# One half of the tokens routed to experts inside the attention before, the other between expert tiles

## The edit

The first half's normalisation, transposes (step U), logits (L) and counts (C) become steps of the last batch of the cross attention, and its scatter and its reload, the load of the experts' weights (4 MB) and the first three weight copies stand in the cross attention's block. In the mixture's block the second half's norm, logits, picks and slots are placed behind the first tiles, and its scatter behind the 7th scatter of results. The ring of weights has 4 buffers in place of 3, the results 30 in place of 4 and the output banks are 3 in place of 2. The 34 products that only kept TensorE busy in the mixture's block are gone. The box features' sines move into the cross attention's block, the product of their size sums from GpSimd to VectorE (behind tile 19), and the next norm is cut into pieces behind tiles 24 to 26. Some buffers now share memory with others that are dead by then.

```diff
         eng.wait_ge(self.ready, self.marked[item])
+ROUTE_AT = {2: "U", 4: "L", 6: "C"}
 def narrow_plan(kinds):
@@ -785,6 +788,8 @@
                 plan.append(("A", b + 2, n - 5))
             if b + 1 < B and n == NG * KB - 1:
                 plan.append(("M", b + 1, 1))
+            if b == B - 1 and kinds == 2 and n in ROUTE_AT:
+                plan.append((ROUTE_AT[n], b))
     plan += late
     return plan + [("T", B - 1, 0), ("T", B - 1, 1)]
...
+        elif kind == "U":
+            norm_tensor(pe, k, norm_sems(k, "moe"), 0, bank)
+        elif kind == "L":
+            mm = route_logits_tensor(pe, k, norm_sems(k, "moe"), 0, bank)
+        elif kind == "C":
+            mm = route_counts_tensor(pe, k, m, 0, bank)
...
+            if m and item == ("X", B - 1, 0, 1):
+                norm_z_scalar(act, k, norm_sems(k, "moe"), 0)
+            elif m and item == ("X", B - 1, 2, 0):
+                route_rows_scalar(act, k, m, norm_sems(k, "moe"), 0)
+            elif m and item == ("X", B - 1, NG - 1, KB - 1):
+                route_odds_scalar(act, m, 0)
             if item == ("X", 0, 1, 1):
                 split_scalar_high(act, n, s, "q", 1)
             elif item == ("X", 0, 2, 0) and kinds == 1:
...
+        elif kind == "U":
+            norm_zT_vector(dve, k, norm_sems(k, "moe"), ring.place(item))
+        elif kind == "L":
+            ins = route_logits_vector(dve, k, m, bank)
+        elif kind == "C":
+            ins = route_counts_vector(dve, k, m, bank)
         elif kind == "O":
...
+        elif kind == "L":
+            ring.wait_read(dve, item)
+            route_pick_vector(dve, k, m, 0, 0)
+            route_pick_vector(dve, k, m, 0, 1)
+        elif kind == "C":
+            ring.wait_read(dve, item)
+            route_slots_vector(dve, k, m, 0)
+            route_shares_vector(dve, k, m, 0)
+            route_owners_vector(dve, k, m, 0)
+        elif item == (("M", B - 1, 1) if m else ("T", B - 2, KB - 1)):
             ring.wait_read(dve, ("O", B // 2 - 1, KB - 1))
             norm_ahead(dve, k, next_sublayer)
+            if m:
+                norm_z_vector(dve, k, norm_sems(k, next_sublayer), 0)
+                route_targets_vector(dve, k, m)
...
         block = ctx.enter_context(nc.Block())
+        @block.sync
+        def _(sp):
+            s.slots.wait_ready(sp, ("A", B - 1, KB - 1))
+            sp.dma_start(m.experts[:, :], ins["experts"]).then_inc(m.experts_loaded, 16)
+            load_slots(sp, k, m, 0)
+        @block.gpsimd
+        def _(pool):
+            pool.memset(m.ones[:, :], 1.0).then_inc(m.mask_ones, 1)
+            pool.wait_ge(k.slots_cleared, 32)
+            route_scatter_pool(pool, k, m, 0)
         @block.vector
         def _(dve):
@@ -1227,7 +1283,10 @@
             add_bias_vector(dve, k, n, s, "q", 2, 0)
             split_vector_rest(dve, n, s, "q", 0)
             split_vector_low(dve, n, s, "q", 0)
-            narrow_vector(dve, k, n, s, 2, second_half, second_sums, "moe")
+            narrow_vector(dve, k, n, s, 2, second_half, second_sums, "moe", m)
+            dve.wait_ge(m.experts_loaded, 16)
+            for j in range(WEIGHT_RING - 1):
+                copy_weights(dve, m, j)
...
+            act.activation(m.below[:, :], k.const[:, CONST_AT["below"]], ACT.Copy).then_inc(m.mask_ones, 1)
+            narrow_scalar(act, k, n, s, 2, HD ** -0.5, None, m)
+            box_sine_scalar(act, k, box, 0)
+            box_square_scalar(act, box, 0)
+            box_size_sine_scalar(act, box)
             project_scalar(act, k, s)
...
 LOADS = (slice(0, 1), slice(1, 3), slice(3, 7), slice(7, HALF_TILES))
-ROUTE_BANKS = (3, 4)
+ROUTE_BANK = 0
 CHUNK_BANK = 2
 HIDDEN_BANKS = (3, 4, 5)
-OUT_BANKS = (6, 7)
-WEIGHT_RING = 3
-OUT_RING = 4
+OUT_BANKS = (6, 7, 1)
+WEIGHT_RING = 4
 UP_TO_NEXT = 0.5 - 1 / (2 * P)
...
+def copy_weights(dve, m, j):
+    if j >= WEIGHT_RING:
+        dve.wait_ge(m.expert_ready, j - WEIGHT_RING + 1)
+    column = dve.value_load(m.weight_at[0:1, j:j + 1], min_val=0, max_val=(E - 1) * 2 * F)
+    dve.tensor_copy(m.w[j % WEIGHT_RING][:, :], m.experts[:, bass.ds(column, 2 * F)]).then_inc(m.w_copied, 1)
...
         def sb(name, shape, dt=F32):
             return ctx.enter_context(nc.sbuf_tensor(name, shape, dt))
-        m = moe_buffers(nc, k, ctx)
-        w = sb("tile_weights", [P, WEIGHT_RING, 2 * F])
+        m.rows.append(sb("token_rows_late", [P, CHOICES, HT, ROW]))
+        m.w.append(sb(f"tile_weights_{WEIGHT_RING - 1}", [P, 2 * F]))
+        box.temp = sb("box_size_products", [P, 2, PER_BATCH])
+        m.slots.append(sb("slot_rows_late", [P, HALF_TILES, ROW]))
...
+        def slot_rows(j):
+            return m.slots[j // HALF_TILES][:, j % HALF_TILES, :]
         @block.sync
         def _(sp):
-            sp.dma_start(m.experts[:, :, :].rearrange("p e f -> p (e f)"), ins["experts"]).then_inc(m.experts_loaded, 16)
+            box_store_pairs(sp, k, box, 0)
+            load_slots(sp, k, m, 1)
             for i in range(2):
-                load_slots(sp, k, m, i)
-            box_store_pairs(sp, k, box, 0)
...
+                    box_store_sizes(sp, k, box)
+                sp.wait_ge(out_stored[i], 16 * HALF_TILES)
                 for c in range(CHOICES):
                     first = c * T + i * (T // 2)
...
-            pool.memset(m.ones[:, :], 1.0).then_inc(m.mask_ones, 1)
-            pool.wait_ge(k.slots_cleared, 32)
-            for i in range(2):
-                route_scatter_pool(pool, k, m, i)
             box_cosine_pool(pool, box, 0)
-            box_size_sums_pool(pool, k, box)
             for j in range(SLOT_TILES):
+                if j == ROUTED_BY:
+                    route_scatter_pool(pool, k, m, 1)
                 pool.wait_ge(weighted, j + 1)
-                pool.indirect_dma_start(k.expert_out, bass.IndirectOffsetOnAxis(m.slots[:, j, D:D + 1].bitcast(U32), 0),
-                                        y[:, j % OUT_RING, :], None).then_inc(out_stored[j % OUT_RING], 16)
+                pool.indirect_dma_start(k.expert_out, bass.IndirectOffsetOnAxis(slot_rows(j)[:, D:D + 1].bitcast(U32), 0),
+                                        y[:, j, :], None).then_inc(out_stored[j // HALF_TILES], 16)
         @block.vector
         def _(dve):
             step = Steps(dve, k)
-            norm_z_vector(dve, k, s, 0)
+            copy_weights(dve, m, WEIGHT_RING - 1)
             route_targets_vector(dve, k, m)
-            norm_zT_vector(dve, k, s)
             norm_vector_half(dve, k, s, 1)
-            for i in range(2):
-                route_pick_vector(dve, k, m, i)
-                route_slots_vector(dve, k, m, i)
-                route_shares_vector(dve, k, m, i)
-                route_owners_vector(dve, k, m, i)
-            def copy_weights(j):
-                if j >= WEIGHT_RING:
-                    dve.wait_ge(expert_ready, j - WEIGHT_RING + 1)
-                column = dve.value_load(m.weight_at[0:1, j:j + 1], min_val=0, max_val=(E - 1) * 2 * F)
-                flat = m.experts[:, :, :].rearrange("p e f -> p (e f)")
-                dve.tensor_copy(w[:, j % WEIGHT_RING, :], flat[:, bass.ds(column, 2 * F)]).then_inc(w_copied, 1)
             def add_half(i):
                 dve.wait_ge(out_loaded[i], 16 * CHOICES)
@@ -1526,36 +1594,37 @@
                 for c in range(CHOICES):
                     step(dve.tensor_tensor(k.x[:, of, :], k.x[:, of, :], back[:, c, of, :], ALU.add))
-            dve.wait_ge(m.experts_loaded, 16)
-            for j in range(WEIGHT_RING):
-                copy_weights(j)
             for j in range(SLOT_TILES):
-                dve.wait_ge(expert_ready, j + 1)
-                if j >= OUT_RING:
-                    dve.wait_ge(out_stored[j % OUT_RING], 16 * (j // OUT_RING))
-                dve.tensor_scalar(y[:, j % OUT_RING, :], k.ps[:, OUT_BANKS[j % 2], 0:D], m.slots[:, j, D + 1:D + 2], None,
+                dve.wait_ge(m.expert_ready, j + 1)
+                dve.tensor_scalar(y[:, j, :], k.ps[:, OUT_BANKS[j % len(OUT_BANKS)], 0:D], slot_rows(j)[:, D + 1:D + 2], None,
                                   ALU.mult).then_inc(weighted, 1)
                 if j + WEIGHT_RING < SLOT_TILES:
-                    copy_weights(j + WEIGHT_RING)
-                if j == SLOT_TILES - 5:
+                    copy_weights(dve, m, j + WEIGHT_RING)
+                if j == LOGITS_AFTER - 2:
+                    dve.wait_ge(m.logits_then_counts, 1)
+                    step(route_logits_vector(dve, k, m, ROUTE_BANK))
+                    route_pick_vector(dve, k, m, 1, 0)
+                elif j == LOGITS_AFTER - 1:
+                    route_pick_vector(dve, k, m, 1, 1)
+                elif j == COUNTS_AFTER - 1:
+                    dve.wait_ge(m.logits_then_counts, 2)
+                    step(route_counts_vector(dve, k, m, ROUTE_BANK))
+                    route_slots_vector(dve, k, m, 1)
+                    route_shares_vector(dve, k, m, 1)
```

(81 more changed lines are left out.)

114 lines of the change are left out of this document (68 added, 46 removed).

## What the kernel has to compute

```python
def _L0_ffn_ref(x, gate_w, w1, w2):
    TOP_K = 2
    E = gate_w.shape[-1]
    gate_probs = jax.nn.softmax(jnp.einsum('bnd,de->bne', x, gate_w), axis=-1)
    top_k_probs, top_k_idx = jax.lax.top_k(gate_probs, TOP_K)
    top_k_weights = top_k_probs / jnp.sum(top_k_probs, axis=-1, keepdims=True)
    comb = jnp.sum(jax.nn.one_hot(top_k_idx, E, dtype=x.dtype) * top_k_weights[..., None], axis=2)
    h = jax.nn.gelu(jnp.einsum('bnd,edf->benf', x, w1))
    expert_out = jnp.einsum('benf,efd->bend', h, w2)
    return jnp.einsum('bne,bend->bnd', comb, expert_out)
...
x = x + _L0_xattn_ref(_layernorm(x), ctx_1024, ctx_1024, ...)
x = x + _L0_ffn_ref(_layernorm(x), L0_ffn_gate_w, L0_ffn_w1, L0_ffn_w2)
x = x + _L1_attn_ref(_layernorm(x), ...)
```

## The kernel as it stood

| what | value |
|---|---|
| median of three runs | 649.14 us |
| the profiled execution's own time | 648.06 us |
| span of the profile | 646.3 us |
| TensorE busy | 516.1 us, 80% of the span |
| VectorE busy | 385.6 us, 60% |
| ScalarE busy | 265.0 us, 41% |
| GpSimd busy | 132.0 us, 20% |
| mean granted TensorE clock | 0.901 |
| 240 first matmuls of the tiles (L1606) | 35.9 us, mean 299 ns |
| 240 second matmuls of the tiles (L1615) | 33.2 us, mean 285 ns |
| 30 copies of tile weights (L1521) | 25.3 us, mean 843 ns |
| 30 scatters of tile results (L1499) | 29.5 us, mean 982 ns |

### Profiler output for the unedited kernel

One profiled execution on the slowest core, in us unless ns is written; L12 is line 12 of the kernel. 1 busy time (PEld: TensorE's weight loads), 2 busy tenths in 40 slices (PEclk: granted clock), 3 DMA queues, 4 the chain that ended last, 5 costly groups with the idle time before them and its releaser, 6 DMA issues. The chain is left out here.

```text
span 646.3 us, 11775 instructions
## 1 busy us (share of the span) xinstructions
PE 516.1 (80%) x4692; PEld 362.1 (56%) x4692; DVE 385.6 (60%) x846; ACT 265.0 (41%) x370; POOL 132.0 (20%) x135
## 2 busy tenths in 40 slices
PE   3965768886557999265679979699989999999884
PEld 3743425443426999243434546486668568667662
DVE  6376785866653556277688746637636653663644
ACT  2553544664513333034556656055236225323112
POOL 2680000000067444240000004705110600000000
PEclk9888677999567999776879999899999999999999
DMA  8200000000617221183000002003700510260001
GB/s 289 88 0 0 3 0 3 1 2 1 260 46 210 82 70 34 49 217 76 0 1 2 3 8 58 1 2 93 102 1 1 139 24 2 81 76 6 2 1 33
DMA packets 29001, 33.39 MB, mean 52 GB/s; under 512 B 3412, under 2 KB 25588, under 8 KB 28628
## 3 DMA queue, kind: packets, MB, share of 16 engines
q1 hardware_dynamic: 27188, 28.62, 17.2%
q0 software_dynamic: 1472, 3.03, 1.4%
q10 hardware_dynamic: 288, 1.00, 0.5%
HBM read 24.19 MB, written 10.44 MB: 54 GB/s over the span
## 5 line engine op out<-in xcount | busy, mean ns | idle before, releaser
L2113 DVE SCALAR_TENSOR_TENSOR box_e<-ps,box_e 128x512 f32<-128x512 f32 x64 | 41.0, 685 | 44.0 <-PE ps L1983 43.9
L2062 ACT ACTIVATE box_e<-ps 128x1024 f32<-128x1024 f32 x32 | 32.8, 1024 | 59.8 <-PE ps L1967 59.3
L1027 ACT ACTIVATE cross_e<-ps 128x1024 f32<-128x1024 f32 x32 | 32.6, 1024 | 30.1 <-PE ps L957 30.0
L2098 DVE TENSOR_REDUCE box_top<-ps 128x4 f32<-128x1024 f32 x32 | 38.4, 1215 | 9.1 <-PE ps L1951 8.7
L1027 ACT ACTIVATE rotary_e<-ps 128x1024 f32<-128x1024 f32 x32 | 32.8, 1024 | 26.6 <-PE ps L957 26.0
L1606 PE MATMUL ps<-slot_columns,tile_weights 128*128 128x128 f32 x240 | 35.9, 299 | 8.7 <-issue 8.6
L1116 DVE TENSOR_REDUCE cross_top<-ps 128x8 f32<-128x1024 f32 x32 | 37.7, 1221 | 6.7 <-PE ps L939 6.4
L1116 DVE TENSOR_REDUCE rotary_top<-ps 128x4 f32<-128x1024 f32 x32 | 37.9, 1220 | 5.7 <-PE ps L939 5.0
L2049 ACT ACTIVATE box_factors<-ps 128x512 f32<-128x512 f32 x16 | 9.6, 597 | 74.6 <-PE ps L2002 74.6
L1606 PEld LDWEIGHTS ps<-slot_columns,tile_weights 128*128 128x128 f32 x240 | 32.9, 213 | 9.2 <-issue 9.2
L1951 PE MATMUL ps<-box_k,box_q 64*128 64x256 f32 x256 | 35.5, 400 | 2.7 <-DVE box_top L2098 2.4
(11 more groups left out here) (300 smaller groups left out, 1084.6 us busy)
## 6 DMA issues: line engine op xcount, KB each, us to landing
expert_weights<-in_experts SPq DMA_DIRECT2D x1, 4096.0 KB, 13.0
box_pairs<-pair_features SPq DMA_DIRECT2D x64, 64.0 KB
pair_features<-late_box_feat SPq DMA_DIRECT2D x3, 1024.0 KB, 3.9
wide<-in_wide SPq DMA_DIRECT2D x4, 512.0 KB, 5.5
slots<-in_empty_slots SPq DMA_DIRECT2D x2, 975.0 KB, 11.5
late_box_rows<-in_box_rows SPq DMA_DIRECT2D x3, 512.0 KB, 5.0
box_pairs<-size_waves SPq DMA_DIRECT2D x16, 80.0 KB
slot_rows<-slots SPq DMA_DIRECT2D x2, 520.0 KB, 5.5
```

The costliest lines, as they stand in the source:

```text
L1027: act.activation(n.e[:, r % 4, :, :].rearrange("p g c -> p (g c)"), k.ps[:, bank:bank + 2, :].rearrange("p a c -> p (a c)"), ACT.Exp, scal ...
L2062: ins_ = act.activation(e[:, (KB * b + item[2]) % 3, 4 * item[3]:4 * item[3] + 4, :].rearrange("p (c a) q -> p a c q", a=2), k.ps[:, bank: ...
L2098: ins_ = dve.tensor_reduce(top[:, t, 4 * item[3]:4 * item[3] + 4].rearrange("p (c a) -> p a c", a=2), k.ps[:, bank:bank + 2, :].rearrange( ...
L2113: ins_ = dve.scalar_tensor_tensor(out=part, in0=k.ps[:, G_BANK + 2 * (n % 2) + r, :] .rearrange("p (h q) -> p h q", h=H), scalar=1e-6, in1 ...
```

## Forecast, written ahead of the run

The prediction took the bound as one dependent chain of routing, scatter and reload, 32.0 us with TensorE nearly empty. First tile about 21 us earlier, tile stretch 4 longer: net 17 us, so 632 us, range 624 to 641.

## Timing with the edit

The edit saved 2.7% of the run time.

The changed kernel took 631.02 us (median of four runs, 629.87 to 632.81), beside 649.07 us for the kernel before (646.11 to 650.06): a ratio of 0.9732, 95% interval 0.9692 to 0.9772, or 18.05 us less. The profiled execution of the changed kernel took 632.81 us, the slowest of the four, with a span of 631.0 us; so the two profiled spans are only 15.3 us apart.

The account below looks back on a forecast made before the run.

Parts of the forecast that it names:

- The first tile starts 21 us earlier: Between cross attention and expert tiles: scatter near 158, reload 11.8 us later, first tile 3.5 us behind, near 173 to 174.
- The cross attention pays 4 us: Last cross batch: TensorE waits for VectorE's picks, final mixing follows the slot arithmetic; end 4 us later, near 168.
- The deeper rings give back part of what the tiles lose: Expert tiles: four weight buffers, three output banks and split norms return part of 18.5 us lost (72.2 against 53.7).
- TensorE stops for 7 us before the second half's rows: At tile 11: rows asked for 7.2 us after the scatter starts but needing 14 us, a stall of some 7 us.
- The 14 us from the first scatter to the landed rows: Second half's rows: scatter and reload take 11.8 us plus landing, 14 us in all.
- the 7.2 us, four tiles at 1.79: Second half's scatter starts behind tile 6; TensorE asks for its rows at tile 11, 4 tiles (7.2 us) later.
- The tile stretch takes 76 us in all: From first expert tile to last weighted result: 76 us, 4 longer than the 72.2 us before.
- The other way: Scatters and VectorE's routing stall tiles by over 20 us, cross attention 5 us later still: 652 us; slower given 0.04.

## Looking back

### Why the prediction was right, and where a term was off

The main cause of the measured 18 us: the first half's routing left the stretch in which TensorE had nothing to do. From the cross attention's last add to the first expert tile 7.5 us passed in place of 32.0, at a price of 3.5 us within the cross attention. With the first half's routing put back, and with it only the first weight copies and the 34 products that keep TensorE busy, the kernel took 647.64 us, beside 646.93 for the kernel before on the same chip (ratio 1.0015), so 16.6 us more than the changed kernel's 631.02, which was timed in other runs, and 18 us by the two ratios.

The prediction was 632 us, and 631.02 was measured. That the two are 1 us apart is partly luck, as the points show:

- **The first tile starts 21 us earlier.** It started 22.7 us earlier (195.22 and 172.57), but 1.6 us of that had been gained before the last batch began (138.98 beside 140.61), so 21.0 are the change's. The first scatter was expected near 158 and started at 157.02; the step from there to the reload was taken at 11.8 us and measured 11.5 (157.02 to 168.53), the one from the reload to the first tile at 3.5 and measured 4.0.
- **The cross attention pays 4 us**, since TensorE waits for the picks and the final mixing comes behind the slot arithmetic. From the first step of the last batch to the last add it paid 3.5 us. The size is right, the way only in part. The wait for the picks was short (0.5 us idle ahead of the counts), and the slot arithmetic did not delay the final mixing: VectorE was through with it and waited 0.55 us for TensorE before the mixing began, and from there to the last add 7.7 us passed in both kernels. The time went into TensorE's added products (0.66 and 1.06 us) and a stop of 1.21 us for an earlier result of VectorE.
- **The deeper rings give back part of what the tiles lose.** The mechanism is right: in the kernel before, new rings alone saved 9.0 us (637.9 beside 646.93), as two stops of TensorE shrank from 4.12 and 4.45 us to 1.75 and 1.65. But the gain does not add up with the move: in the changed kernel, with all three rings as before, the time was 631.92 us and the ratio 0.9794 (0.974 to 0.9848), against 0.9732 (0.9692 to 0.9772); from the cross attention's last add to the last add of expert results the rings are worth 1.4 to 2.7 us there (93.09 us with the old rings, 91.69 in the changed kernel, 90.36 there with four result buffers; one execution each). A candidate for the difference is that a delay before tile 11 shortens the stop there (it fell from 11.5 to 9.1 us); the long product of the box features, which cost 4.1 us of stop before, is moved as well in this kernel. The two were not separated, nor was the worth of moving the product.
- **TensorE stops for 7 us before the second half's rows.** This is the term that was mis-sized: the stop was 11.5 us. The 14 us from the first scatter to the landed rows were right (195.96 to 209.83 is 13.9). Wrong were the 7.2 us, four tiles at 1.79, which I put between the start of the scatter and TensorE's ask. The scatter stands in GpSimd's order behind the results of tiles 0 to 6, and these wait for VectorE, which was busy with the slot arithmetic until 193.65; meanwhile TensorE, with three output banks, had run ahead. It finished tile 11's hidden products at 198.32, only 2.4 us after the scatter had begun. With two output banks and three weight buffers it came there 4.7 us after the start, and the stop was 9.1 us. That the stop is worth its length is shown: with TensorE's ask moved behind tile 14, it shrank by 5.5 us, and the kernel took 625.14 us (ratio 0.965).
- **The tile stretch takes 76 us in all.** It took 75.5, from 172.57 to the start of the last weighting at 248.10, as the 72.2 us of the kernel before are counted (195.22 to 267.40). The stop was 4.5 us longer than assumed and the other losses 5.0 us shorter: above 30 tiles at 1.79 us and the stop, 15.3 us had been allowed, and 75.5 - 53.7 - 11.5 = 10.3 were measured. That these two errors cancel is luck.
- **Behind the last result** nothing was foreseen, and 1.5 us were lost: from the start of the last weighting to the add of the results 8.65 us passed (248.10 to 256.75), before 7.17, since the last three results were weighted at once and GpSimd sent them one after the other, the last at 250.73. The sum over the stretch is thus -22.7 + 3.4 + 1.5 = -17.8 us, as measured between the last adds (274.57 and 256.75); 17 were forecast. Of the 17.8, 1.6 us lie ahead of the last batch.
- **The other way, tiles stalled by more than 20 us and a cross attention 5 us later still, ending at 652 us,** did not come about: the tile stretch grew by 3.4 us. Taken with the first tile 21 us earlier, its terms add up to 653 us (649 - 21 + 20 + 5).

The placement of the second half's routing between the tiles was no visible part of the gain. With that routing ahead of the first tile, and the first half still in the cross attention, the kernel took 626.32 us (ratio 0.9694, 0.964 to 0.9747): the first tile came 10.9 us later, and the tiles took 16.0 us less. With four result buffers in place of 30 the changed kernel took 630.42 us (0.9762, 0.9716 to 0.9808). The move of the first half gained in both surroundings that were run, but how much depends on them: 16.6 us by the medians with the second half between the tiles, and with it up front 637.9 (the kernel before with new buffers) less 626.32, some 12 us (by the ratios 0.9844 and 0.9694 some 10), between kernels that also differ in where the size product and the sines stand.

### What to carry to other kernels

When a chain of small dependent operations and transfers stands between two dense stages, start it inside the stage ahead as soon as its inputs exist, and look at the idle time of the engine that waits rather than at busy time. When the second part of such a chain is then spread between tiles, set the distance between its start and the first request for its result by what scatter and reload take (14 us here), and reckon that an in-order engine may run ahead of the queue that starts the chain: here the request came 2.4 us after the start, and moving it back by three tiles shortened the stop by 5.5 us. Gains from deeper rings and from a new order don't add up: the buffers were worth 9.0 us alone, and beside the move 1.4 to 2.7 us by the timelines of single executions.

### What the runs showed of the hardware

TensorE's clock after a stop. The windows of three kernels (start and end, length, then us busy and number of instructions of PE, PEld, DVE, ACT and POOL, granted clock PEclk, DMA share, GB/s); first the kernel before, behind its stop of 4.1 us:

```profile
205.70:209.00 3.30, 3.27 (x15) 3.30 (x16) 0.79 (x2) 0.93 (x2) 1.86 (x2) 0.50 1.02 319
```

The kernel before with new buffers, behind its stop of 1.75 us:

```profile
202.60:206.00 3.40, 3.40 (x31) 3.40 (x31) 1.94 (x5) 1.07 (x2) 2.79 (x3) 1.00 0.97 269
```

The changed kernel, behind its stop of 11.5 us, and the stretch after it:

```profile
209.80:213.50 3.70, 3.67 (x18) 3.70 (x19) 1.04 (x2) 0.28 (x1) 1.32 (x2) 0.51 0.96 267
213.50:218.00 4.50, 4.50 (x42) 4.50 (x42) 2.09 (x4) 1.79 (x3) 2.04 (x3) 1.00 0.11 38
```

Behind stops of 4.1 and 11.5 us the granted clock was 0.50 and 0.51, that is 1.2 GHz, and 15 and 18 matmuls were done in 3.3 and 3.7 us; behind the stop of 1.75 us it stayed at 1.00, which is 2.4 GHz, and 31 were done in 3.4 us. So shortening such a stop gave back more than its length. The Trainium skill, page "TensorE: Matmul & The Clock Gate", section "What's actually happening", says that the slow clock is the default and that activity lifts it; the windows above agree.

GpSimd and VectorE side by side. Timeline of the kernel before:

```profile
200.32 1.07 POOL L403 TENSOR_SCALAR early_box_feat<-early_box_feat 128x1024 f32<-128x1024 f32 x1
...
200.59 5.04 DVE L1521 COPY tile_weights<-expert_weights 128x1024 f32 x1 [0.37 <-issue]
...
201.33 3.74 POOL L450 TENSOR_TENSOR early_box_turns_of<-box_size_turns,box 80x2048 f32<-80x2048 f32 x1
```

and of the changed kernel, where the same product is VectorE's:

```profile
231.41 2.28 DVE L450 TENSOR_TENSOR box_size_products<-box_size_turns,box 80x2048 f32<-80x2048 f32 x1
...
231.66 1.06 PE L1674 MATMUL ps<-slot_columns,tile_weights 128*128 128x128 f32 x8
...
233.00 1.06 PE L1683 MATMUL ps<-tile_weights,hidden 128*128 128x128 f32 x8
```

A weight copy that takes 0.69 us alone took 5.04 us here. It started beside a GpSimd instruction of 1.07 us, was not done when GpSimd's product of 3.74 us followed, and ended 0.6 us behind that (205.63 and 205.07); TensorE's stop of 4.12 us ended right behind the copy, at 205.73. On VectorE the product took 2.28 us and TensorE's lines show no idle time. The Trainium skill, page "SBUF — State Buffer", section "Who interferes with whom", says that the two engines share a pair of ports, which an instruction that uses it, as a copy can, holds for its whole length while the other engine is blocked; these rows agree, with the copy blocked behind two instructions in a row.
